# First attention with four heads side by side, and the first norm fed from a channel-wise scratch

## The diff under test

Four heads are now one group. The four row groups of PO hold four heads in place of four key blocks. V's spare 16 columns of every head are ones, so a group's 32 rows hold 16 rows of value sums and 16 equal rows of denominators. ScalarE copies PO to SBUF and a DMA sends it, channel-wise, to the new scratch `at`. Q, K and V have three slots of four heads; E holds 24 tiles; the max ring has four banks, and the score banks are one of two tiles and one of one tile, used in turn. The maxima of four heads are turned in one transpose. The order of the work is the string ORDER, 12 chunks, 12 tiles and 3 value steps (of four heads each) a cycle; 272 chunks run ahead.

`first_norm` loads values and denominators in pieces, takes the reciprocal on VectorE and the product on GpSimd, projects straight from that layout, and runs sums, statistics, norms and transposes tile by tile in one stream; the square root and reciprocal are a power on GpSimd for four tiles at a time, and ScalarE copies the transposes straight to X1T.

```diff
-            nc.gpsimd.memset(V[:, :, :, :], 0.0).then_inc(v_init, 1)
-            pool.wait_ge(v_init, 1)
-            nc.gpsimd.memset(V[:, :, :, HD:HD + 1], 1.0).then_inc(v_init, 1)
+            nc.gpsimd.memset(V[:, :, :, :], 1.0).then_inc(v_init, 1)
...
+GH = 4
+NG = NBH // GH
+PERIODS = NCH * TT
+NP_ALL = NG * PERIODS
+TILES = NP_ALL * GH
+ESLOTS_B = 24
+SLOTS = 3
+MSLOTS = 4
+AHEAD = 4
+CHUNKS_G = GH * TT * NCH
+CYCLE = 3
+ORDER = "CVCSCCSVSCCCSSCCCSVSSCC"
+LOADS = GH * 6 * 16
+SHIFTS = GH * 16
...
+        E = sb("b_e", [P, ESLOTS_B, CH], FP32)
...
+        OT = [sb(f"b_ot{i}", [P, CH], FP32) for i in range(2)]
...
+        PSA = pb("b_psa", [P, 2, CH])
+        PSB = pb("b_psb", [P, 1, CH])
...
+        def tiles_of(u):
+            first = 3 * (u // 2)
+            return [t for t in ([first, first + 1] if u % 2 == 0 else [first + 2]) if t < TILES]
+        def unit_of(t):
+            return t // 3 * 2 + (t % 3 == 2)
+        def cycles(first, last):
+            chunk = 0 if first == 0 else CHUNKS_G + AHEAD * GH + CYCLE * GH * first
+            def next_chunk():
+                nonlocal chunk
+                if chunk < NG * CHUNKS_G:
+                    yield ("chunk", chunk)
+                    chunk += 1
+                    if chunk % CHUNKS_G == 3 and chunk > CHUNKS_G:
+                        yield ("turn", chunk // CHUNKS_G - 1)
+                    if chunk == NG * CHUNKS_G:
+                        yield ("turn", NG - 1)
+            if first == 0:
+                for g in range(SLOTS):
+                    yield ("load", g)
+                for _ in range(CHUNKS_G + AHEAD * GH):
+                    yield from next_chunk()
+            for c in range(first, last):
+                unit, values = 8 * c, CYCLE * c - 2
+                for kind in ORDER:
+                    if kind == "C":
+                        yield from next_chunk()
+                    elif kind == "S":
+                        if tiles_of(unit):
+                            yield ("unit", unit)
+                        unit += 1
+                    else:
+                        if 0 <= values < NP_ALL:
+                            if values % TT == 0:
+                                yield ("fresh", values // TT)
+                            yield ("values", values)
+                            if values % TT == TT - 1:
+                                yield ("quarter", values // TT)
+                            if (values + 1) % PERIODS == 0 and (values + 1) // PERIODS + 2 < NG:
+                                yield ("load", (values + 1) // PERIODS + 2)
+                        values += 1
...
+                elif kind == "quarter":
+                    sp.wait_ge(ot_ready, at("quarter", k + 1, i))
+                    sp.dma_start(d["at"][bass.ds(at("quarter", k, i), 1), :, :].rearrange("q r f -> r (q f)"),
+                                 OT[k % 2][:, :]).then_inc(ot_out[k % 2], 16)
...
+                if kind == "unit":
+                    if k >= 2:
+                        pe.wait_ge(e_ready, at("unit", k - 1, i))
+                    bank = PSA if k % 2 == 0 else PSB
+                    for c, t in enumerate(tiles_of(k)):
+                        g, h, quarter, j = t // (PERIODS * GH), t % GH, t // (TT * GH) % NCH, t // GH % TT
+                        if t % (PERIODS * GH) == 0:
+                            pe.wait_ge(m_in, at("group", g + 1, i) * SHIFTS)
+                        rows = slice(h % 2 * TILE, (h % 2 + 1) * TILE)
+                        last = pe.matmul(bank[:, c, :], K[g % SLOTS][h // 2][rows, j * P:(j + 1) * P],
+                                         Q[g % SLOTS][h // 2][rows, quarter * CH:(quarter + 1) * CH], start=True, stop=True)
...
+                    g, pair, t, c, half = k // CHUNKS_G, k // (2 * TT * NCH) % 2, k // (2 * NCH) % TT, k // 2 % NCH, k % 2
+                    if k % CHUNKS_G == 0:
+                        pe.wait_ge(group_in[g % SLOTS], at("slot", g // SLOTS + 1, i) * LOADS)
+                    if k % CHUNKS_G == 3 and g > 0:
+                        pe.wait_ge(mt_ready, at("group", g, i))
+                    if k >= MSLOTS:
+                        pe.wait_ge(ring_read, at("chunk", k - MSLOTS + 1, i))
+                    rows = slice(half * TILE, (half + 1) * TILE)
+                    pe.matmul(PM[k % MSLOTS][:, :], Q[g % SLOTS][pair][rows, t * P:(t + 1) * P],
+                              K[g % SLOTS][pair][rows, c * CH:(c + 1) * CH], start=True, stop=True).then_inc(ring_ready, 1)
...
+                    pe.wait_ge(neg_ready, at("group", k + 1, i))
+                    pe.transpose(PM[MSLOTS - 1][:, 0:P], NP[:, :, :, :].rearrange("p h r t -> p (h r t)").bitcast(FP32),
+                                 IDF[:, :]).then_inc(turned, 1)
+                elif kind == "fresh":
+                    if k > 0:
+                        pe.wait_ge(ot_ready, at("quarter", k, i))
...
+                    g, j = k // PERIODS, k % TT
+                    pe.wait_ge(e_ready, at("unit", unit_of(GH * k + GH - 1) + 1, i))
+                    for h in range(GH):
+                        last = pe.matmul(PO[h * VW:(h + 1) * VW, :], V[g % SLOTS][:, h, j, :],
+                                         E[:, (GH * k + h) % ESLOTS_B, :], start=(j == 0), stop=(j == TT - 1))
+                    last.then_inc(av_done, 1)
...
+                    tiles = tiles_of(k)
+                    if tiles[-1] >= ESLOTS_B:
+                        act.wait_ge(av_done, at("period", (tiles[-1] - ESLOTS_B) // GH + 1, i))
+                    place = tiles[0] % ESLOTS_B
+                    bank = PSA if k % 2 == 0 else PSB
+                    nc.scalar.activation(E[:, place:place + len(tiles), :], bank[:, 0:len(tiles), :], ACT.Exp,
+                                         scale=HD ** -0.5).then_inc(e_ready, 1)
+                elif kind == "quarter":
+                    act.wait_ge(av_done, at("quarter", k + 1, i) * TT)
+                    if k >= 2:
+                        act.wait_ge(ot_out[k % 2], at("quarter", k - k % 2, i) * 8)
+                    nc.scalar.copy(OT[k % 2][:, :], PO[:, :]).then_inc(ot_ready, 1)
...
-                o = pm[:, 0:OUTW].rearrange("p (t f) -> p t f", f=32)
-                nc.vector.reciprocal(DEN[:, half, :, :], o[:, :, HD:HD + 1]).then_inc(den_ready, 1)
-                dve.wait_ge(den_ready, h * 2 + half + 1)
-                return nc.vector.tensor_tensor(ATT[:, bass.ds(h * TT + half * (TT // 2), TT // 2), :], o[:, :, 0:HD],
-                                               DEN[:, half, :, :].to_broadcast([P, TT // 2, HD]), ALU.mult)
...
+            def load_values(b, q):
+                for g in range(NG // B):
+                    rows = d["at"][(b * (NG // B) + g) * NCH + q, :, :].rearrange("(h s r) f -> s h r f", h=GH, s=2)
+                    lanes = slice(g % 2 * (P // 2), (g % 2 + 1) * (P // 2))
+                    for s, to in enumerate((AV, DN)):
+                        sp.dma_start(to[b % 2][lanes, g // 2, q * CH:(q + 1) * CH], rows[s]).then_inc(av_in[b % 2][q], 16)
...
+            def scale(m):
+                part = slice(m % NCH * CH, (m % NCH + 1) * CH)
+                to, by = AV[m // NCH % 2][:, :, part], DN[m // NCH % 2][:, :, part]
+                pool.wait_ge(inv_ready, m + 1)
+                nc.gpsimd.tensor_tensor(to, to, by, ALU.mult).then_inc(av_ready, 1)
+            scale(0)
+            scale(1)
+            for k in range(NT // GROUP):
+                if k + 2 < B * NCH:
+                    scale(k + 2)
+                pool.wait_ge(var_ready, k + 1)
+                mine = MV[:, k * GROUP:(k + 1) * GROUP, :]
+                nc.gpsimd.tensor_tensor(mine[:, :, 3:4], mine[:, :, 2:3], POW[:, :, :], ALU.pow).then_inc(std_ready, 1)
...
+            def project(n):
+                b, t = n // TT, n % TT
+                if n % (TT // NCH) == 0:
+                    pe.wait_ge(av_ready, n // (TT // NCH) + 1)
+                if n >= 4:
+                    pe.wait_ge(sum_ready, n - 3)
+                py = PY[n % 4][:, 0:C]
+                for c in range(CT):
+                    pe.matmul(py, AV[b % 2][:, c, t * P:(t + 1) * P], WO[:, c, :], start=(c == 0), stop=False)
+                pe.matmul(py, ONES[:, :], BO[:, :], start=False, stop=True).then_inc(y_ready, 1)
+            def turn(n):
+                b, t = n // TT, n % TT
+                pe.wait_ge(norm_ready, n + 1)
+                if n >= 2:
+                    pe.wait_ge(x1t_ready, n - 1)
+                for c in range(CT):
+                    last = pe.transpose(PT[n % 2][:, c, :], X[b % 2][:, t, c * P:(c + 1) * P], IDF[:, :])
+                last.then_inc(turned, 1)
+            for n in range(NT + TURN_LAG):
+                if n < NT:
+                    project(n)
+                if n >= TURN_LAG:
+                    turn(n - TURN_LAG)
...
+            for n in range(NT):
+                act.wait_ge(turned, n + 1)
```

(219 more changed lines are left out.)

201 lines of the change are left out of this document (37 added, 164 removed).

## The program it belongs to

```python
q = _rope(proj(Wq, bq)); k = _rope(proj(Wk, bk)); v = proj(Wv, bv)
scores = einsum('bhtd,bhsd->bhts', q, k) / scale
attn = softmax(scores, axis=-1)
out = einsum('bhts,bhsd->bhtd', attn, v)
x1 = layernorm(x + einsum('btc,oc->bto', out, Wo) + bo)
x2 = layernorm(x1 + mosa_branch(x1) + dense_branch(x1))
```

## Baseline

| what | value |
|---|---|
| time, median of 3 runs | 7170.28 us (7160.04 to 7191.92) |
| the profiled execution's own time | 7202.73 us |
| span of the profiled execution | 7200.5 us |
| busy TensorE / VectorE / ScalarE / GpSimd | 6396.1 / 5025.7 / 3231.5 / 1855.1 us |
| granted TensorE clock, mean | 0.906 of full speed |

### One profiled run, no edit

One profiled execution on the slowest core, in us unless ns is written; L12 is line 12 of the kernel. 1 busy time (PEld: TensorE's weight loads), 2 busy tenths in 40 slices (PEclk: granted clock), 3 DMA queues, 4 the chain that ended last, 5 costly groups with the idle time before them and its releaser, 6 DMA issues. The chain is left out here.

```text
span 7200.5 us, 103881 instructions
## 1 busy us (share of the span) xinstructions
PE 6396.1 (89%) x31272; PEld 3185.3 (44%) x31272; DVE 5025.7 (70%) x8974; ACT 3231.5 (45%) x3980; POOL 1855.1 (26%) x1291
## 2 busy tenths in 40 slices
PE   8699999999999999999998737699998998999898
PEld 4344444444444444444444325445554554555454
DVE  5488878888788787888822864466667667666765
ACT  2156666666666666666631213233332333333333
POOL 5300000000000000000011126455555555555555
PEclk9789999999999999999965857799999999999999
DMA  5311111111111111111012514433233223322321
GB/s 214 150 42 41 35 41 35 42 35 42 34 42 35 41 36 41 36 43 34 22 61 95 131 39 88 116 85 81 67 83 103 71 72 104 81 67 80 104 72 39
DMA packets 307834, 482.23 MB, mean 67 GB/s; under 512 B 99619, under 2 KB 182117, under 8 KB 288389
## 3 DMA queue, kind: packets, MB, share of 16 engines
q1 hardware_dynamic: 292868, 456.76, 21.4%
q0 software_dynamic: 14464, 18.97, 1.6%
HBM read 260.60 MB, written 109.08 MB: 51 GB/s over the span
## 5 line engine op out<-in xcount | busy, mean ns | idle before, releaser
L496 DVE TENSOR_REDUCE b_mx<-b_pm 128x1 f32<-128x512 f32 x4096 | 2555.6, 683 | 487.7 <-PE b_pm L426 476.9
L470 ACT ACTIVATE b_e<-b_ps 128x1024 f32<-128x1024 f32 x2048 | 1998.9, 1022 | 1200.1 <-PE b_ps L416 1180.6
L426 PE MATMUL b_pm<-b_k,b_q 64*128 64x512 f32 x4096 | 1587.7, 479 | 128.3 <-DMA b_v<-scratch_vs 59.8
L426 PEld LDWEIGHTS b_pm<-b_k,b_q 64*128 64x128 f32 x4096 | 729.7, 199 | 1521.3 <-DVE b_mx L496 1285.4
L416 PE MATMUL b_ps<-b_q,b_k 64*128 64x512 f32 x4096 | 1291.9, 452 | 46.9 <-issue 31.3
L1632 ACT ACTIVATE d_e<-d_ps 128x1024 f32<-128x1024 f32 (+1 forms) x640 | 600.8, 939 | 1311.4 <-PE d_ps L1586 745.9
L444 PE MATMUL b_po<-b_e,b_v 128*32 128x512 f32 x8192 | 1170.8, 645 | 0.9 <-ACT b_e L470 0.6
L1693 DVE TENSOR_REDUCE d_mx<-d_pm 128x1 f32<-128x512 f32 (+3 forms) x1280 | 736.0, 603 | 355.0 <-PE d_pm L1566 213.9
L1516 POOL TENSOR_TENSOR d_esum<-d_esum,d_e 128x1024 f32<-128x1024 f32 (+1 forms) x384 | 808.0, 2104 | 548.1 <-ACT d_e L1632 541.4
L602 POOL MEMSET c_ones<- 1x128 f32 x1 | 0.2, 194 | 3351.5 <-POOLq L235 3351.5
L1565 PE MATMUL d_pm<-d_ks,d_qq 128*128 128x512 f32 (+3 forms) x1280 | 573.2, 448 | 158.2 <-DMA d_lo<-d_zero 61.9
(11 more groups left out here) (173 smaller groups left out, 6671.3 us busy)
## 6 DMA issues: line engine op xcount, KB each, us to landing
d_xc<-scratch_x1t SPq DMA_DIRECT2D x128, 512.0 KB, 4.8
b_q<-scratch_qs SPq DMA_DIRECT2D x128, 256.0 KB
b_k<-scratch_ks SPq DMA_DIRECT2D x128, 256.0 KB
d_qq<-d_h SPq DMA_DIRECT2D x256, 128.0 KB
scratch_qs<-a_s SPq DMA_DIRECT2D x8, 2048.0 KB, 6.7
scratch_ks<-a_s SPq DMA_DIRECT2D x8, 2048.0 KB, 6.6
scratch_vs<-a_v SPq DMA_DIRECT2D x4, 4096.0 KB, 17.6
b_q<-scratch_qs SPq DMA_DIRECT2D x128, 128.0 KB
```

What stands on the lines that cost most here:

```text
L426: pe.matmul(pm[:, :], Q[e % NB][rows, t * P:(t + 1) * P], K[e % NB][rows, c * CH:(c + 1) * CH], start=True, stop=True).then_inc(ring_ready, 1)
L470: nc.scalar.activation(E[:, k % PSLOTS, :], PS[k % 2][:, :], ACT.Exp, scale=HD ** -0.5).then_inc(e_ready, 1)
L496: nc.vector.reduce_max(MX[:, t, c:c + 1], pm[:, :], AX.X).then_inc(ring_read, 1)
```

## Forecast, written ahead of the run

It took VectorE, with TensorE having no more slack, to bound the attention loop, and TensorE at clock 0.50 the norm. 7170 us less 410 in the attention and 65 in the norm gives 6695, range 6560 to 6860.

## Timing with the edit

The edit saved 6.7% of the run time.

The changed kernel takes 6688.55 us, median of four runs (6681.7 to 6691.4), against 7165.16 for the kernel before (7159.6 to 7191.92): a ratio of 0.9327, 95% interval 0.9301 to 0.9352. Which stage holds these 44 us the traces don't tell.

A forecast was written before the change was run, and what follows sets the result against it.

The forecast's parts named there:

- 2960 were forecast: First attention after the change: 169 us ahead, 2581 for 3824 tiles, about 150 behind, some 60 for narrower score banks.
- 3372 were reckoned: First attention before the change: 64 heads times 52.0 us plus 45 ahead.
- 410 were forecast: Saving in the first attention, 2960 us against 3372.
- 65 were: Saving in the norm behind the first attention, taken off the whole time, in us.
- The 8.8 us a head put down to gathering: Attention: a head takes 52.0 us, its loops 43.2; the rest lies at two gathering steps and the 0.65 clock after.
- The loop itself stays as wide.: Attention's loop of four score tiles: still 0.675 us a tile after the change, as the new order pairs both row halves.
- 60 us were set aside for them: Attention: some 60 us added for score banks 2 and 1 tiles wide instead of 2 and 2.
- The rival: Attention: narrower score banks stall TensorE, clock stays low, 10.5 us instead of 8.1 a cycle, about 7400 us; slower 0.05.
- Run-in and run-out: Attention's ends: 272 chunks ahead at VectorE's 0.62 us, 169 us; 272 tiles behind at ScalarE's rate, about 150.
- the lost transposes (43 us): Norm: its first transposes go, 21.5 us per 32 tiles, so 43 us saved.
- pauses (20): Norm: pauses between batches go, an estimated 20 us saved.
- The clock did stay at 0.50: Norm: set by TensorE at a granted clock of 0.50, assumed unchanged.

## Looking back

### Why the prediction was right, and where its parts were not

The forecast of 6695 us (6560 to 6860) met 6688.55, and its direction and main stage were right. Its parts were not. In the traces the attention took 2786 us where 2960 were forecast, and 3320 before where 3372 were reckoned; its end came 514 us sooner where 410 were forecast, and the norm gave 8 where 65 were.

**The main cause.** Two things made the attention shorter. Without the gathering steps alone (the small matmuls twice a head, the reciprocals and products behind them), the kernel before needed 2977 us for its attention in place of 3320, and its clock rose from 0.93 to 0.97: 343 us. With only three of the four max banks usable, the changed kernel needed 3068 us in place of 2786: 283 us. In this chain, 3320, 2977, 3068, 2786, the middle step of plus 91 is all else: the new order and narrower score banks, one turn for four heads, fewer passes of the program's loop, and a longer run-in and run-out. By whole times the same chain is 7164, 6866, 6976 and 6689 us, so 298 and 288 for the two, since the trace of before is a long execution. The bank was tested in the new order only: what it gives in the old one, and what four heads at a time give alone, no run shows.

**The 8.8 us a head put down to gathering.** The reading was that a head takes 52.0 us where its sixteen loops need 43.2, all of it lost at the gathering steps and the low clock behind them. The 52.0 is too high: the 3000 us it was counted over start at 300 us and hold 38 ahead of the first chunk; from one turn of the maxima to the next a head took 51.5 us. Leaving the gathering out gave 5.4 a head (4.7 by whole times). Up to 2.5 more sat at the turn: in the head that was followed through, a wait of 1.06 us and then a value step of 1.86 where 1.07 is usual. The rest lies in every fourth head, which took about 3 us more than the others before the change and about 5 without the gathering (with one small matmul left in); why, no run shows. The change turns the maxima 16 times and not 64, so part of the credit went to the wrong step, though to one that mostly went too. The sixteen small matmuls of a gathering step are eight in the program, each with two records in the trace; the 1.96 us are right.

**"The loop itself stays as wide."** This is the step that failed. The loop was taken as TensorE's, 0.675 us a tile with no slack; after the change it is 0.622. In the kernel before, TensorE's weight loads (PEld) wait twice a loop until VectorE frees a max bank, once during a value step and once ahead of the next:

```profile
1500.93 0.18 PEld L426 LDWEIGHTS b_pm<-b_k,b_q 64*128 64x128 f32 x1 [0.84 <-DVE b_mx L496]
...
1502.21 0.18 PEld L426 LDWEIGHTS b_pm<-b_k,b_q 64*128 64x128 f32 x1 [0.52 <-DVE b_mx L496]
```

So each engine waited for the other. VectorE, whose maxima cost 0.62 a tile, idled 0.22 us a loop, and the runs point to the ring of three, which runs dry while TensorE does a value step. With four banks 42 maxima follow each other in 26.33 us; held to three, in the same order, VectorE idles 0.55 us after each six, at a clock of 0.99. For 3824 tiles, 0.053 less is 203 us that the sum did not have. Some 75 of them were lost again: the middle of the attention took 2453 us, 0.641 a tile, and VectorE idled 98 us in it, in part behind the turns of the groups (the clock is 0.79 behind the one shown). Putting the value step ahead of the chunks in the three-bank kernel made the loop 2.93 us instead of 2.70, and the whole 7477 us: there the order has to feed VectorE before the long value step, not to pair TensorE's matmuls. The Trainium skill's page "Perfetto Trace Analysis", section Optimization Strategy, says that one gap, repeating on the engine that should be saturated, can mean too few buffers for the next tile; the trace of this case agrees, 0.22 us each loop with three banks and none shown with four.

**Score banks two and one tile wide.** 60 us were set aside for them. TensorE waits 243 us for them in all, mostly 0.7 to 0.9 us once a cycle, but VectorE's maxima go on without a gap meanwhile. The rival, that these waits keep the clock low and make it slower, did not come about; the clock is 0.98.

**Run-in and run-out.** 169 and about 150 us were forecast; from the first chunk to the first score tile it is 164.5 us, and from the last chunk to the end 168.

**What the forecast left out.** The first chunk comes 20 us later: it waits 81 us for the loads of a group, where a head's took 60.

**The norm.** The sum counted the lost transposes (43 us) and pauses (20). The clock did stay at 0.50, and a tile of the stream takes 3.47 us. But the projection phase before also took 3.47 a tile, and the second transposes took the first ones' place in it: the stream is 254 us, where projections, transposes and pauses were 281 before, and 24 us are lost ahead of it, since the first projection waits for the scratch, a reciprocal of 6.54 us and a product of 2.34. Cutting the reciprocals to one column did not shorten the stage (293 us): the first projection came 6.7 us sooner, but the second batch began at 3250 us in both, when its x had come, and the waits for x rose from 20.6 to 46.7 us in all.

So two errors of opposite sign, 104 us too little in the attention and 57 too much in the norm, and a pair of traces that lie 44 us further apart than the medians, left a total that fits better than its terms. That the total came within 7 us was luck.

### What to carry to other kernels

Where a producer feeds a nearly saturated engine through a ring, read the small gap of that engine in every loop before calling the producer the bound: in the new order one more bank was worth 283 us, and another order with the old ring cost 314 (7477 against 7164). Count a serial step's cost by leaving it out, since a lower clock and waits behind it are easily put down to the wrong neighbour. And when a stage is turned into a stream, its first item's chain and its input transfers become terms of the sum.

### What the runs showed of the hardware that was not expected

VectorE's reciprocal of 128x1024 f32 takes 6.54 us, 6.4 ns a column, while GpSimd's product of the same size takes 2.34, and maxima over 512 columns, one right behind the other, 0.62 each (1.2 ns a column). The Trainium skill's page "VectorE: DVE Perf Modes", section First, the fixed hardware budget, says that the reciprocal divides iteratively, with a repeat count of 8; the trace shows the time and not how it comes about.

Score tiles and max chunks are matmuls over 64 of 128 rows (64*128 in their lines). In the kernel after, six of them follow one value step and start within 0.95 us, from 1506.09 to the next value step at 1507.04, so 0.16 each. In the kernel before, one chunk alone ahead of a value step took 0.42 us until that step began (1502.21 to 1502.63):

```profile
1506.09 0.51 PE L407 MATMUL b_psa<-b_q,b_k 64*128 64x512 f32 x2
1506.43 0.39 PE L407 MATMUL b_psb<-b_q,b_k 64*128 64x512 f32 x1
1506.44 0.67 PE L421 MATMUL b_pm<-b_k,b_q 64*128 64x512 f32 x3
1507.04 1.07 PE L437 MATMUL b_po<-b_e,b_v 128*32 128x512 f32 x8
...
1502.21 0.50 PE L426 MATMUL b_pm<-b_k,b_q 64*128 64x512 f32 x1
1502.63 1.07 PE L444 MATMUL b_po<-b_e,b_v 128*32 128x512 f32 x8
```

The six take the two halves in turn; what matmuls on one half only would take, no run shows.
